# Finding the sixteen best expert scores from a candidate set of 87 pairs in place of 54

### What does this kernel compute?

```python
sim = einsum('pbnhd,hkpd->pbnhk', q, keys)          # 8 heads, two lists of 32
sx, ix = top_k(sim[0], 16)
sy, iy = top_k(sim[1], 16)
all_scores = sx[..., :, None] + sy[..., None, :]     # 256 pairs
scores, pk = top_k(all_scores, 16)
h = einsum('bnd,bnhkd->bnhk', xn, table_down[indices])
h = gelu(h) * softmax(scores)
out = einsum('bnhk,bnhkd->bnd', h, table_up[indices])
```

### Which lines change?

One MAX8 for each list, more pairs, other places.

Each list now yields its eight best only, by one MAX8. The candidates of a head are all 32 scores of either list beside the best of the other, and 23 pairs of lower ranks, 87 in all. They are added in two halves of four heads, in units 0 and 1, ahead of `parts` in GpSimd's queue of unit 0 and ahead of the head's addition in unit 1. The sort takes three MAX8 and two MATCH_REPLACE8 for each head, spread over units 1 to 4; the separate maximum is gone.

```diff
-BLOCKS = [(0, 1, 16), (1, 1, 8), (2, 2, 5), (4, 4, 3), (8, 8, 1)]
-CANDS = sum(r * c for _, r, c in BLOCKS)
+BLOCKS = [(1, 1, 7), (2, 2, 4), (4, 4, 2)]
+CANDS = 2 * KEYS + sum(r * c for _, r, c in BLOCKS)
...
         meanvar = sb("meanvar", [P, 2])
         scale = sb("scale", [P, 3])
         minus_half = sb("minus_half", [P, 2])
-        top = sb("top", [P, HEADS, 2, TOPK])
-        rest = sb("rest", [P, 2 * HEADS, KEYS])
+        top = sb("top", [P, HEADS, 2, 8])
         cands = sb("cands", [P, HEADS, CANDS])
         cands_a = sb("cands_a", [P, HEADS, CANDS])
         cands_b = sb("cands_b", [P, HEADS, CANDS])
-        best = sb("best", [P, HEADS, TOPK + 2])
+        best = sb("best", [P, HEADS, 1 + 24])
         best_d = sb("best_d", [P, HEADS, TOPK])
         best_e = sb("best_e", [P, HEADS, TOPK])
         z_sum = sb("z_sum", [P, HEADS])
...
                     xt = x_all[:, 2 * j:2 * j + 2, :] if isinstance(j, int) else x_all[:, bass.ds(j * 2, 2), :]
                     nc.gpsimd.tensor_tensor(xt, xt, r_scaled[:, :, :], ALU.add).then_inc(att_added, 1)
-            def candidates(m):
-                reach(pool, ranked, m + 1)
-                at = 0
+            def candidates(m, half):
+                reach(pool, ranked[half], m + 1)
+                hs = slice(half * 4, half * 4 + 4)
+                scores = sim[:, m.odd(), :, :].rearrange("p (h a) k -> p h a k", a=2)[:, hs]
+                for p in range(2):
+                    nc.gpsimd.tensor_tensor(cands[:, hs, p * KEYS:(p + 1) * KEYS], scores[:, :, p, :],
+                                            top[:, hs, 1 - p, 0:1].to_broadcast([P, 4, KEYS]), ALU.add)
+                at = 2 * KEYS
                 for a0, rows, cols in BLOCKS:
-                    shape = [P, HEADS, rows, cols]
-                    xs = top[:, :, 0, a0:a0 + rows].unsqueeze(3).to_broadcast(shape)
-                    ys = top[:, :, 1, 0:cols].unsqueeze(2).to_broadcast(shape)
-                    o = cands[:, :, at:at + rows * cols].rearrange("p h (a b) -> p h a b", a=rows)
+                    shape = [P, 4, rows, cols]
+                    xs = top[:, hs, 0, a0:a0 + rows].unsqueeze(3).to_broadcast(shape)
+                    ys = top[:, hs, 1, 1:1 + cols].unsqueeze(2).to_broadcast(shape)
+                    o = cands[:, hs, at:at + rows * cols].rearrange("p h (a b) -> p h a b", a=rows)
                     last = nc.gpsimd.tensor_tensor(o, xs, ys, ALU.add)
                     at += rows * cols
-                last.then_inc(cands_ready, 1)
+                last.then_inc(cands_ready[half], 1)
             def below_best(m):
                 reach(pool, best_ready, m + 1)
-                nc.gpsimd.tensor_tensor(best_d[:, :, :], best[:, :, 1:TOPK + 1],
+                nc.gpsimd.tensor_tensor(best_d[:, :, :], best[:, :, 2:TOPK + 2],
                                         best[:, :, 1:2].to_broadcast([P, HEADS, TOPK]),
                                         ALU.subtract).then_inc(best_d_ready, 1)
...
                         below_best(ahead1)
                     for stage, h in stages:
                         attention(stage, j, h)
-                    if u == 2 and ahead1:
-                        candidates(ahead1)
+                    if u in (0, 1) and ahead1:
+                        candidates(ahead1, u)
                     if u > 0 and main:
                         add_head(main, u)
                     if u == 0 and ahead1:
...
                 v.tensor_scalar(z[:, :], x_rows(tile_of(m)), meanvar[:, 0:1], scale[:, 2:3],
                                 ALU.subtract, ALU.mult).then_inc(z_ready, 1)
-            def sort_scores(m, heads):
-                groups = [(h, p) for h in heads for p in range(2)]
-                done = [step(v.max(top[:, h, p, 0:8], sim[:, m.odd(), 2 * h + p, :])) for h, p in groups]
-                for i, (h, p) in enumerate(groups):
-                    use(done[i])
-                    done[i] = step(v.match_replace(out=rest[:, 2 * h + p, :], in_to_replace=top[:, h, p, 0:8],
-                                                   in_values=sim[:, m.odd(), 2 * h + p, :], imm_value=LOWEST))
-                for i, (h, p) in enumerate(groups):
-                    use(done[i])
-                    ins = v.max(top[:, h, p, 8:16], rest[:, 2 * h + p, :])
-                    if (h, p) == (HEADS - 1, 1):
-                        ins.then_inc(ranked, 1)
-                    else:
-                        step(ins)
-            def sort_candidates(m, heads):
+            def sort_scores(m, half):
+                for h in range(half * 4, half * 4 + 4):
+                    for p in range(2):
+                        last = v.max(top[:, h, p, :], sim[:, m.odd(), 2 * h + p, :])
+                last.then_inc(ranked[half], 1)
+            def best_sixteen(m, half):
                 use(1)
-                reach(dve, cands_ready, m + 1)
+                reach(dve, cands_ready[half], m + 1)
+                heads = range(half * 4, half * 4 + 4)
                 done = [step(v.max(best[:, h, 1:9], cands[:, h, :])) for h in heads]
                 for i, h in enumerate(heads):
                     use(done[i])
...
                 for i, h in enumerate(heads):
                     use(done[i])
                     done[i] = step(v.max(best[:, h, 9:17], cands_a[:, h, :]))
+                return done
+            def best_after(half, done):
+                heads = range(half * 4, half * 4 + 4)
                 for i, h in enumerate(heads):
                     use(done[i])
-                    ins = v.match_replace(out=cands_b[:, h, :], in_to_replace=best[:, h, 9:17],
-                                          in_values=cands_a[:, h, :], imm_value=LOWEST)
+                    done[i] = step(v.match_replace(out=cands_b[:, h, :], in_to_replace=best[:, h, 9:17],
+                                                   in_values=cands_a[:, h, :], imm_value=LOWEST))
+                for i, h in enumerate(heads):
+                    use(done[i])
+                    ins = v.max(best[:, h, 17:25], cands_b[:, h, :])
                     if h == HEADS - 1:
                         ins.then_inc(best_ready, 1)
                     else:
                         step(ins)
             def threshold(m):
                 reach(dve, best_ready, m + 1)
-                use(step(v.reduce_max(best[:, :, TOPK + 1], cands_b[:, :, :], AX.X)))
-                step(v.reduce_sum(thr[:, m.odd(), :], best[:, :, TOPK:TOPK + 2], AX.X))
+                step(v.reduce_sum(thr[:, m.odd(), :], best[:, :, TOPK + 1:TOPK + 3], AX.X))
             def sum_best(m):
                 reach(dve, best_e_ready, m + 1)
...
                     if u == 0 and ahead2:
                         use(stats_at)
                         variance(ahead2, ahead1 + 1 if ahead1 else 0,
-                                 lambda: ahead1 and sort_scores(ahead1, (0, 1, 2)))
+                                 lambda: ahead1 and sort_scores(ahead1, 0))
                     if not ahead1:
                         continue
                     if u == 0 and not ahead2:
-                        sort_scores(ahead1, (0, 1, 2))
+                        sort_scores(ahead1, 0)
+                    if u == 0:
+                        sort_scores(ahead1, 1)
                     if u == 1:
-                        sort_scores(ahead1, (3, 4, 5, 6, 7))
+                        half_sorted = best_sixteen(ahead1, 0)
+                    if u == 2:
+                        best_after(0, half_sorted)
                     if u == 3:
-                        sort_candidates(ahead1, range(0, 4))
+                        half_sorted = best_sixteen(ahead1, 1)
                     if u == 4:
-                        sort_candidates(ahead1, range(4, 8))
+                        best_after(1, half_sorted)
                     if u == 5:
                         threshold(ahead1)
                 restart()
```

More of the change, by code:

```diff
@@ L218, in build @@
         lowT_ready = sem("lowT_ready")
-        ranked = sem("ranked")
-        cands_ready = sem("cands_ready")
+        ranked = [sem("ranked_0_to_3"), sem("ranked_4_to_7")]
+        cands_ready = [sem("cands_0_to_3_ready"), sem("cands_4_to_7_ready")]
         best_ready = sem("best_ready")
```

### What did one profiled run look like?

One profiled execution on the slowest core, in us unless ns is written; L12 is line 12 of the kernel. 1 busy time (PEld: TensorE's weight loads), 2 busy tenths in 40 slices (PEclk: granted clock), 3 DMA queues, 4 the chain that ended last, 5 costly groups with the idle time before them and its releaser, 6 DMA issues.

```text
span 2463.4 us, 37170 instructions
## 1 busy us (share of the span) xinstructions
PE 1854.3 (75%) x8373; PEld 1076.8 (44%) x8514; DVE 1869.7 (76%) x9720; ACT 1606.8 (65%) x3349; POOL 1840.6 (75%) x1558
## 2 busy tenths in 40 slices
PE   4776787877778787777878787787878778786756
PEld 2344443544444354444535344453534445354432
DVE  6852887887888788788878878787887878774745
ACT  3553676776767577776757777675767767575644
POOL 4851787887878788787878878787887878784556
PEclk9888898999989899998989999898999999898976
DMA  4000000000000000000000000000000000000000
GB/s 157 1 1 0 1 1 3 1 2 1 1 2 0 3 0 3 0 1 2 0 3 0 3 0 1 2 0 3 0 3 0 1 2 0 3 1 3 1 3 3
DMA packets 5662, 13.09 MB, mean 5 GB/s; under 512 B 1040, under 2 KB 4240, under 8 KB 4816
## 3 DMA queue, kind: packets, MB, share of 16 engines
q1 hardware_dynamic: 5520, 11.75, 1.3%
HBM read 9.65 MB, written 2.10 MB: 5 GB/s over the span
## 4 chain that ended last, share of the span: by engine, by line
PE 36%; DVE 22%; ACT 21%; issue 12%; POOL 9%; POOLq 0%; DMA 0%; DVEq 0%; SPq 0%; ACTq 0%
PE att_s L509 9%; DVE w_buf L966 6%; ACT e_buf L627 6%; PE s_ps L431 5%; POOL p_acc L827 4%; PE s_ps L427 4%; PE att_m L501 4%; PE att_m L525 3%; ACT e_att L685 3%; ACT att_s L685 3%; PE misc L482 3%; DVE a_att L1010 3%; PE s_ps L468 2%; ACT aT L691 2%; ACT L658 2%
## 5 line engine op out<-in xcount | busy, mean ns | idle before, releaser
L827 POOL TENSOR_TENSOR p_acc<-p_acc,w_buf 128x1024 f32<-128x1024 f32 x448 | 1054.5, 2354 | 329.4 <-DVE w_buf L966 322.8
L627 ACT ACTIVATE e_buf<-s_ps,bias 128x1024 f32<-128x1024 f32 x512 | 574.5, 1122 | 323.3 <-PE s_ps L431 321.1
L966 DVE SCALAR_TENSOR_TENSOR w_buf<-s_ps,thr,e_buf 128x1024 f32<-128x1024 f32 x448 | 570.2, 1276 | 70.0 <-ACT e_buf L627 68.8
L509 PE MATMUL att_s<-xlT,t_sb 128*128 128x256 f32 x1024 | 284.7, 427 | 139.6 <-DVE a_att L1010 139.6
L427 PE MATMUL s_ps<-select_sb,high_midT 128*128 128x512 bf16 x883 | 296.5, 406 | 67.0 <-ACT act_h L657 29.4
L431 PE MATMUL s_ps<-select_sb,lowT 64*128 64x512 bf16 x1024 | 324.5, 398 | 0.5 <-issue 0.4
L509 PEld LDWEIGHTS att_s<-xlT,t_sb 128*128 128x128 f32 x1024 | 206.2, 211 | 205.1 <-issue 174.9
L525 PE MATMUL att_m<-aT,xl 128*128 128x256 f32 x512 | 138.6, 393 | 73.0 <-ACT aT L691 73.0
L995 DVE TENSOR_REDUCE neg_max<-att_s 128x4 f32<-128x1024 f32 x128 | 155.8, 1218 | 30.0 <-PE att_s L509 29.8
L531 PE MATMUL att_m<-wn_sb,yT 128*128 128x256 f32 x512 | 142.0, 400 | 41.1 <-ACT t_sb L679 34.6
L501 PE MATMUL att_m<-xlT,m_sb 128*128 128x256 f32 x512 | 155.2, 429 | 15.1 <-ACT yT L694 14.5
(11 more groups left out here) (102 smaller groups left out, 4010.4 us busy)
## 6 DMA issues: line engine op xcount, KB each, us to landing
out<-x_all SPq DMA_DIRECT2D x16, 128.0 KB, 1.8
x_all<-x SPq DMA_DIRECT2D x1, 1792.0 KB, 19.8
wqa_sb<-wq_a SPq DMA_DIRECT2D x1, 1024.0 KB, 7.5
wka_sb<-wk_a SPq DMA_DIRECT2D x1, 1024.0 KB, 9.5
wva_sb<-wv_a SPq DMA_DIRECT2D x1, 1024.0 KB, 11.6
woT_sb<-woT SPq DMA_DIRECT2D x1, 1024.0 KB, 13.4
wn_sb<-wvT SPq DMA_DIRECT2D x1, 1024.0 KB, 15.4
wq_sb<-wq SPq DMA_DIRECT2D x1, 512.0 KB, 4.9
```

The source lines that it names most:

```text
L509: last = mm(att_s[:, q, b * 256:(b + 1) * 256], t_sb[:, b * 256 + q * P:b * 256 + (q + 1) * P], xlT[:, :], start=True, stop=True)
L627: go(e_buf[:, h % 2, :], s_ps[:, h % 2, :], ACT.Exp, scale=0.5, bias=bias[:, n.odd(), h:h + 1]).then_inc(exp_done, 1)
L827: nc.gpsimd.tensor_tensor(p_acc[:, n.odd(), :], p_acc[:, n.odd(), :], w_buf[:, added.odd(), :], ALU.add).then_inc(head_added, 1)
L966: v.scalar_tensor_tensor(dst, s_ps[:, h % 2, :], thr[:, n.odd(), h:h + 1], e_buf[:, h % 2, :], ALU.is_ge, ALU.mult).then_inc(mask_done, 1)
```

### What were the times without the change?

| line, engine | what | count | mean ns |
|---|---|---|---|
| L905, L912 VectorE | MAX8 of 32 scores, first and second | 1024 each | 177 |
| L908 VectorE | MATCH_REPLACE8 of 32 scores | 1024 | 176 |
| L922, L929 VectorE | MAX8 of 54 pairs | 512 each | 202 |
| L925, L932 VectorE | MATCH_REPLACE8 of 54 pairs | 512 each | 199 |
| L941 VectorE | maximum of the 54 pairs left, 8 heads | 64 | 594 |
| L811 GpSimd | adding pairs, 64 / 80 / 96 / 128 elements | 128 / 64 / 64 / 64 | 311 / 336 / 360 / 418 |
| L775, L777, L780 GpSimd | the three operations of `parts` | 64 each | 1157, 1156, 1163 |
| L827 GpSimd | adding a head, 1024 elements | 448 | 2354 |

### What was expected?

No engine was taken as full; a chain passing from engine to engine sets the end. VectorE's 20 to 40 us gain against 40 to 60 us for delayed transposes made about 20 us slower: 2486 us, range 2428 to 2535 us.

### Faster or slower?

Change in run time: +1.7%.

The changed kernel takes 2507.12 us (median, 2503.52 to 2508.98); the kernel before takes 2465.66 us. The ratio is 1.0166, with an interval of 1.0148 to 1.0184. The forecast had the direction and a range that holds the time, but at 2486 us it gave only half of the loss.

A forecast was written before the change was run, and what follows sets the result against it.

The forecast's parts named there:

- VectorE's saving: Net VectorE work falls about 1.7 us in a step, 110 us in all; 20 to 40 us of it counted.
- The sort of the pairs: VectorE's sort of pairs grows by some 0.036 us per operation; with a third MAX8, about 2.7 us in a step.
- GpSimd's extra work: Ten additions in place of five on GpSimd, about 3.1 us for 1.56 us, the first half ahead of the parts.
- the term for TensorE's transposes: Parts come later, delaying TensorE's transposes on the chain: 57 to 114 us, about half absorbed by slack, 40 to 60 counted.
- The 38: Number of places where TensorE's transposes were said to wait for the parts already, each delayed 1.5 to 3 us.
- The delay of 3 us: In the step read, waiting for MAX8 and 1.5 us of additions bring the parts to 1219.2 from 1216.19 us.
- The other side that was named: Transposes' delay absorbed by later waits, VectorE's 1.7 us off the chain every second step: near 2430 us; chance of faster 0.30.

### Why the prediction had the direction right and the size wrong

**The main cause.** In unit 0 the change puts GpSimd's additions for four heads, and the wait for VectorE's ranking that they need, ahead of the three operations that split the next tile's scores into bfloat16 parts. TensorE needs those parts for its transposes at the end of unit 1. With the additions moved behind the parts, and nothing else changed, the kernel took 2440.9 us in place of 2507.1 us (2465.7 us before the change). So the place costs 66 us, and the rest of the change saves 25 us, all its parts together.

**Right: VectorE's saving is small on the chain.** The forecast was 1.7 us less VectorE work in a step, of which 20 to 40 us in all would show. The profile has 2.0 us (1869.7 to 1741.6 us busy), and 25 us showed with the additions behind the parts, net of all else that the change did (VectorE waits 96 us for pairs there, in all). The sort of the pairs grew as priced: a MAX8 over 87 pairs takes 235 ns, over 54 it took 202 and over 32 177.

**Right: the place of the additions on GpSimd is what hurts, and not their number.** The kernel before with five such additions ahead of the parts took 2519.7 us, with the same five behind them 2469.3 us. GpSimd's extra work was priced at 1.5 us in a step, twice the five additions of before; its busy time grew by 67 us, 1.05 us in a step, as five of the new additions take 1.3 us from the start of the first to the start of what follows. Means overstate such short operations: in the profile before, the five additions have means that sum to 1.74 us, and the next operation began 1.52 us after the first of them. The Trainium skill, Perfetto Trace Analysis, section GPSIMD Engine Instruction, says to time GpSimd's operations by the spacing of their starts and not by the spans shown; this trace agrees.

**Wrong: the term for TensorE's transposes.** The forecast counted 40 to 60 us, by taking a delay of 1.5 to 3 us at 38 places and letting slack absorb half. It measured 66 us. Of the 21 us that the forecast fell short, 16 lie in this term (66 against the middle, 50) and 5 in VectorE's saving (25 against 30). Each factor of the term was off, so that it came as near as it did is luck in part. Half of the product, 57 to 114 us, is 28 to 57 us and not 40 to 60, so by its own factors the term would have been further off.

- The 38 was misread: it counts 18 waits of matmuls and 20 of their weight loads. After the change they wait in 49 of 64, so waits that did not exist before matter as well.
- The delay of 3 us, read in one step, was right for two of four steps only (2.8 and 2.9 us); in the other two the parts come 1.3 us later, by the additions alone, as the ranking is done in time. Nor did slack take half of each: of the two steps delayed by 2.8 and 2.9 us one grew by nothing and one by 1.4 us, against the kernel with the additions behind the parts, and of the two delayed by 1.3 us one grew by 0.9 and one by 2.6 us.
- The largest loss stands where the delay is small. Steps of four lengths alternate, and the one of 35.5 us became 38.8 us though its parts come only 1.3 us later. In one such step that was read TensorE's wait grew from 2.95 to 3.98 us, its granted clock behind the wait fell from 1.00 to 0.50 (from 2.4 to 1.2 GHz), and eight score matmuls took 3.73 us in place of 1.95 (2.95 to 3.73 us in ten such steps). With 56 transposes of no use put into that wait, the score matmuls took 1.95 us and the step 36.9 us. The forecast had no term for the clock. The Trainium skill, TensorE: Matmul & The Clock Gate, Part 1, says that the half rate is the default state and that activity releases it; the traces here agree, since the 56 transposes, whose results nothing reads, left the granted clock at 1.00 behind the wait, where it was 0.50 without them.

**What the two parts of the delay cost.** With the additions ahead of the parts but no wait for the ranking, the kernel took 2469.0 us. So of the 66 us, the additions' time is 28 us (2469.0 less 2440.9) and the ranking's wait 38 us (2507.1 less 2469.0). With five such additions put into the kernel before, ahead of the parts, the loss was larger, 50 us against the same five behind them, so the shares depend on what else the kernel does.

**The other side that was named**, 2430 us if the delay of the transposes were absorbed and VectorE's saving came off, was not the outcome; 2440.9 us with the parts first shows about what that saving is worth. By the forecast's own figures (1.7 us in every second of 64 steps, 54 us) this side would have been 2411 us.

**Open.** How much of the 66 us is the clock in total isn't settled. In the step of 35.5 us that became 38.8 us, the runs split the growth: with the clock held by 56 transposes it was 36.9 us long, so 1.4 us are the later parts and 1.9 us the clock. In the step that the ranking's wait lengthened from 32.1 to 33.5 us, 1.1 us are the delay and 0.3 us the clock, which fell in two such steps of ten. In the step that grew by 0.9 us no run separates the two. And what the clock costs can't be added up step by step: filling the wait in the one step gained 1.9 us there and lost 2.5 us in the three others, and the whole kernel took 2502.7 us, which is not clear of the changed kernel's 2507.1 us; 24 transposes ahead of the wait in every step gave 2465.6 us, but by 2.2 us in a step other than the one aimed at, where these matmuls had run at the lower clock before the change too (the transposes took 1.04 us).

### What carries over to other kernels?

When work is moved between places of an in-order queue, look at what stands right behind the new place and who waits for it, not at the engine's busy share: the same 1.3 us in each step cost the kernel before 3.8 us behind the parts and 54 us ahead of them. An operation that waits for another engine carries that wait to everything behind it in its queue. Where the engine that waits in the end is TensorE, price its matmuls behind the wait at the lower clock too, from rows of the same trace, and read a count of waits per engine row, since matmuls and weight loads may both be counted, as in the 38 here.

### What did the runs show of the hardware?

The clock's loss moves. With the clock held in the one step (score matmuls 1.95 us in place of 3.73), the step that comes two later went from 33.5 to 34.9 us. Its transposes of the parts took 1.01 us behind a wait of 1.98 us, the lower level, in all ten such steps; in the changed kernel they did so in two of ten.

The length of a wait alone doesn't tell what follows it. In the kernel before, a wait of 2.95 us left the granted clock at 1.00, and the score matmuls took 1.95 us; with the additions behind the parts, a wait of 2.94 us in a step of the same kind was followed by score matmuls that took 3.37 us, as the timeline below shows; that was so in four of ten such steps, with waits of 2.94 to 2.96 us in all ten. In the changed kernel, a wait of 1.88 to 1.89 us in the same place of ten rounds was followed by the lower level in two of them (eight transposes in 1.04 us) and by the full clock in eight (0.62 us).

```profile
1137.76 0.62 PE L450 MATMUL misc<-ident_b,high_mid 128*128 128x128 bf16 x8 [2.94 <-POOL low L781]
1138.21 3.37 PE L510 MATMUL att_s<-xlT,t_sb 128*128 128x256 f32 x8
```
